# Row 0 of a two-layer graph kernel: seven opening products, chunks 2 and 3 split ahead of y's second and third block, and y's third block made after chunk 1

## What was changed

There are seven products of zeros in place of five. x's third block is loaded after chunk 2 and not after chunk 3. In row 0 ScalarE and VectorE take chunk 2, y's block 1, chunk 3, y's block 2; before, the order was y's block 1, chunk 2, chunk 3, chunk 4, y's block 2, chunk 5. TensorE makes y's block 2 between chunks 1 and 2 and not between chunks 2 and 3.

```diff
-FILLERS = 5
+FILLERS = 7
...
-            x_follows = {1: 1, 3: 2}
+            x_follows = {1: 1, 2: 2}
...
-                    if r == 0 and at < 2:
-                        round_y(at)
-                    if r == 0 and at >= 5 and at % 2 == 1:
+                    if r == 0 and at == 0:
+                        round_y(0)
+                    if r == 0 and at >= 7 and at % 2 == 1:
                         round_y(at // 2)
                     if not chunks[n].native:
                         round_chunk(n)
+                    if r == 0 and at in (2, 3):
+                        round_y(at - 1)
...
-                    if r == 0 and at < 2:
-                        rest_of_y(at)
-                    if r == 0 and at >= 5 and at % 2 == 1:
+                    if r == 0 and at == 0:
+                        rest_of_y(0)
+                    if r == 0 and at >= 7 and at % 2 == 1:
                         rest_of_y(at // 2)
...
                     if not chunks[n].native:
                         rest_of_chunk(n)
+                    if r == 0 and at in (2, 3):
+                        rest_of_y(at - 1)
...
-                    if n == 0:
-                        sum_y(1)
-                    if n == 2:
-                        sum_y(2)
+                    if n < 2:
+                        sum_y(n + 1)
```

## The computation

```python
x, adj            # (8192, 128) and (8192, 8192), float32; W1, W2 (128, 128); b1, b2 (128,)
h = relu(adj @ (x @ W1) + b1)
h = relu(adj @ (h @ W2) + b2)
out = layernorm(x + h, axis=-1)
```

## The kernel as it stood

| | before |
|---|---|
| time, median of 3 (lowest to highest) | 1453.94 us (1453.62 to 1454.6) |
| profiled execution: its time, its span | 1453.96 us, 1452.2 us |
| TensorE busy | 1441.9 us (99% of the span) |
| VectorE, ScalarE busy | 1050.4 us (72%), 870.7 us (60%) |
| chain that ended last | TensorE 99% |
| TensorE busy from 13 to 58.5 us | 45.14 of 45.5 us |
| DMA from 13 to 58.5 us | 393 GB/s, share 1.02 |

### One profiled run, no edit

The page is one execution under the profiler, slowest core; times in us unless marked ns, Lnnn a source line. Parts: engine busy times, 40 slices in busy tenths (PEclk is TensorE's granted clock), DMA queues, the critical chain, the costliest instruction groups (busy, mean ns, idle before and its releaser), DMA issues.

```text
span 1452.2 us, 16752 instructions
## 1 busy us (share of the span) xinstructions
PE 1441.9 (99%) x6438; PEld 1185.3 (82%) x6438; DVE 1050.4 (72%) x1030; ACT 870.7 (60%) x914; POOL 0.2 (0%) x4
## 2 busy tenths in 40 slices
PE   9999999999999999999999999999999999999998
PEld 7888888888888888888888888888888888888775
DVE  6888877777777776767667667667667667666887
ACT  5777766666565655555555555555555446545786
POOL 0000000000000000000000000000000000000000
PEclk9999999999999999999999999999999999999999
DMA  9998897879787887868878878868878788989996
GB/s 377 348 379 291 295 343 261 307 269 322 230 307 234 295 275 254 288 223 292 277 249 278 269 247 281 266 230 277 266 234 275 242 259 284 316 311 333 328 336 212
DMA packets 117150, 412.35 MB, mean 284 GB/s; under 512 B 13264, under 2 KB 13648, under 8 KB 117072
## 3 DMA queue, kind: packets, MB, share of 16 engines
q1 hardware_dynamic: 116928, 411.23, 82.5%
q10 hardware_dynamic: 144, 0.07, 0.0%
HBM read 407.05 MB, written 4.19 MB: 283 GB/s over the span
## 4 chain that ended last, share of the span: by engine, by line
PE 99%; DVE 0%; DMA 0%; ACT 0%; issue 0%; ACTq 0%
PE one L533 16%; PE one L535 16%; PE one L537 16%; PE again L537 8%; PE again L533 8%; PE again L535 8%; PE two L537 7%; PE two L535 7%; PE two L533 7%; PE again L529 2%; PE small L555 1%; PE small L544 1%; PE one L564 0%; DMA w_sb<-w 0%; PE one L529 0%; DVE a_lo L393 0%
## 5 line engine op out<-in xcount | busy, mean ns | idle before, releaser
L393 DVE TENSOR_TENSOR a_lo<-a_raw,a_hi 128x1024 fp32r<-128x1024 f32 x704 | 856.3, 1223 | 331.3 <-ACT a_hi L310 294.1
L310 ACT CAST a_hi<-a_raw 128x1024 fp32r<-128x1024 f32 x704 | 736.4, 1050 | 484.3 <-PE two L537 347.8
L533 PE MATMUL one<-a_hi,y_lo 128*128 128x512 f32 x1020 | 399.4, 392 | 1.3 <-DVE a_lo L393 1.3
L535 PE MATMUL one<-a_hi,y_hi 128*128 128x512 f32 x1020 | 397.0, 389 | 0.0
L537 PE MATMUL one<-a_lo,y_hi 128*128 128x512 f32 x1020 | 396.9, 389 | 0.0
L533 PEld LDWEIGHTS one<-a_hi,y_lo 128*128 128x128 f32 x1020 | 191.6, 188 | 40.7 <-issue 2.1
L537 PEld LDWEIGHTS one<-a_lo,y_hi 128*128 128x128 f32 x1020 | 191.5, 188 | 39.7
L535 PEld LDWEIGHTS one<-a_hi,y_hi 128*128 128x128 f32 x1020 | 191.6, 188 | 38.7
L533 PE MATMUL again<-a_hi,z_lo 128*128 128x512 f32 x544 | 219.3, 403 | 0.1
L537 PE MATMUL again<-a_lo,z_hi 128*128 128x512 f32 x544 | 212.0, 390 | 0.0
L535 PE MATMUL again<-a_hi,z_hi 128*128 128x512 f32 x544 | 211.8, 389 | 0.0
(11 more groups left out here) (46 smaller groups left out, 319.9 us busy)
## 6 DMA issues: line engine op xcount, KB each, us to landing
a_raw<-a_t SPq DMA_DIRECT2D x712, 512.0 KB, 5.0
z_place<-a_t SPq DMA_DIRECT2D x40, 512.0 KB, 5.0
side<-x_t SPq DMA_DIRECT2D x16, 256.0 KB, 7.9
x_again<-x_t SPq DMA_DIRECT2D x16, 256.0 KB, 5.3
y_place<-a_t SPq DMA_DIRECT2D x8, 512.0 KB, 6.0
out<-side SPq DMA_DIRECT2D x16, 256.0 KB, 5.6
w_sb<-w ACTq DMA_DIRECT2D x1, 64.0 KB, 3.4
w_sb<-w SPq DMA_DIRECT2D x1, 64.0 KB, 4.1
```

The lines of the kernel that those rows point to most:

```text
L310: nc.scalar.copy(hi(n), raw(n)).then_inc(a_hi_made, 1)
L393: nc.vector.tensor_tensor(lo(n), raw(n), hi(n), ALU.subtract).then_inc(a_lo_made, 1)
L533: nc.tensor.matmul(total(s), lo_of[:, c.kb, k], a_hi[:, split[n] % HI, t, :], start=begins, stop=False, skip_group_check=goes_on)
L535: nc.tensor.matmul(total(s), hi_of[:, c.kb, k], a_hi[:, split[n] % HI, t, :], start=False, stop=False, skip_group_check=goes_on)
```

## Measured

The edit hardly moved the run time (-0.13%).

| | before | after |
|---|---|---|
| time, median of 22 (lowest to highest) | 1453.99 us (1453.08 to 1454.78) | 1452.1 us (1451.53 to 1452.65) |
| ratio to before, 95% interval | | 0.9987 (0.9981 to 0.9992) |
| profiled execution: its time, its span | 1453.96 us, 1452.2 us | 1451.9 us, 1450.1 us |
| TensorE idle ahead of chunk 2 | 1.25 us | 0.41 us |

The kernel is 1.89 us (0.13%) faster, where 2.55 us were forecast.

A forecast was written before the change was run, and what follows sets the result against it. TensorE was taken as the limit, hardly stopping after 13.36 us. Gains of 1.5 us (clock) and 1.25 us (wait ahead of chunk 2), less 0.2 us of delay, made 2.55 us: 1451.4 us, 8 times in 10 between 1450.7 and 1452.9 us.

The forecast's parts named there:

- the outcome held likeliest: Whole kernel: a time within 0.2% of before, given a chance of 0.71; faster by over 0.2% had 0.27, slower 0.02.
- the earlier clock: Opening of row 0: TensorE's clock rises about 3 us earlier, near chunk 0's start; chunk 0 takes 1.9 us, 1.5 us gained.
- the second gain: Ahead of chunk 2: TensorE's idle 1.25 us is spent on y's third block (1.05 us); up to 1.25 us gained.
- the order of the splits: Ahead of chunk 2: the chunk is split while y's second block is still being made, part of the up to 1.25 us.
- the two gains: On TensorE in row 0: 1.5 us from the clock and up to 1.25 us from the wait ahead of chunk 2.
- chunk 4's slack: Chunk 3 arrives half a block's load later; chunk 4 still has some half a microsecond in hand, so no new wait.
- A delay of 0.2 us of y's first block: Ahead of chunk 0: two more products of zeros, 0.5 us each, fill the 0.67 us gap and cost some 0.2 us.
- the three terms: The sum in row 0: 1.5 us of clock, 1.25 us of wait ahead of chunk 2, less 0.2 us of delay.
- the slower end that was named: Row 0: clock unmoved, y held back a full 1 us, wait ahead of chunk 2 as long; about 1455 us, slower 0.02.
- the late clock: Part of the about 1455 us case, in row 0's opening: TensorE's clock rises where it did before; slower had chance 0.02.
- the full 1 us of delay by the zeros: Part of the about 1455 us case: the added products of zeros hold y back by a full 1 us; slower 0.02.

## Afterwards

### Why the prediction came out as it did

The forecast was 1451.4 us and the measured time is 1452.1 us, in the range given and within 0.2% of the time before, the outcome held likeliest. The direction was right, and so was the earlier clock; of the second gain the part with y's third block was right, while the order of the splits, with seven products, brought nothing that can be measured. The sum, 2.55 us against 1.89 us, was 0.66 us too large.

**The main cause.** Row 0 is where TensorE can be late, and behind it TensorE does not stop (45.50 of 45.5 us busy from 13 to 58.5 us). The change starts chunk 2, the first one that has to be split, 1.26 us sooner (12.10 against 13.36 us), and makes y's third block (block 2 of the diff), 0.89 us, ahead of it, in time that was a wait before. Together that is 2.15 us, of which 2.09 us are still there two chunks on and 2.1 us in the span of the profiled execution; the median of 22 gives 1.89 us. By parts: seven products with the old order were 0.96 us faster than the kernel before (a gain whose 95% interval just takes in none); with y's third block moved ahead as well, but y's second block still split ahead of chunk 2, the gain was 1.94 us; with chunk 2 split first in addition, the change itself, 1.89 us. So the zeros and the place of y's third block are worth about 1 us each, and the order of the two splits, on top of them, nothing that can be measured.

**The clock.** The prediction said that two more products of zeros close TensorE's break of 0.67 us ahead of y's first block, that the clock rises about 3 us sooner, and that chunk 0 takes 1.5 us less. The break closed, and chunk 0's four records took 2.12 us and not 3.41 us, a saving of 1.3 us. Over the traces: with seven products chunk 0 took 1.96 to 2.12 us in five kernels, with five it took 3.41, 2.40 and 3.19 us in three. With five products, and a break of 0.67 to 0.86 us, the rise fell within chunk 0 or at its end, at another place each time; with seven and no break it fell at chunk 0's start or ahead of it. Whether it is the closed break or the added work that brings the rise forward no run tells apart. The Trainium skill ("TensorE: Matmul & The Clock Gate", section "What's actually happening") says that "the default state is throttled, and activity releases the throttle", and that the point of the rise differs from run to run. The traces agree with both: chunk 0 took 1.96 to 2.12 us with more work ahead of it and 2.40 to 3.41 us with less, another time in each trace with five products.

**The step that failed: the two gains were added.** The sum took 1.5 us of clock and 1.25 us of wait as if both came off the end in full. For that chunk 2 would have had to be ready as soon as TensorE was, 11.69 us in the trace of the change (12.10 - 0.41). It is not: its load lands at 9.12 us, and 1.05 us of rounding, 1.23 us for its rest and 0.61 us for the rest of y's second block follow one after the other, which ends at 12.06 us however fast TensorE is. A faster TensorE only waits longer for it; 0.41 us of the 1.25 us remain. The runs of the halves say the same: the new order with five products gained 1.61 us and seven products in the old order 0.96 us, 2.57 us when added up, and both at once 1.89 us. The prediction looked at the order of the splits and at chunk 4's slack, and did not ask when chunk 2 arrives. That this is the cause was shown by a kernel that takes the load of chunk 1 out of the way and multiplies chunk 0's data in its place: chunk 2 was rounded from 8.71 us on, TensorE waited for nothing ahead of it, and the kernel was 2.49 us faster than before, nearly the 2.55 us of the forecast. There the two products of zeros are worth 1.04 us (1452.36 us with five, 1451.32 us with seven); with chunk 2's landing as it is they add only 0.3 us to the new order (1452.43 against 1452.1 us).

**The cost of the zeros.** A delay of 0.2 us of y's first block was put in the sum (two products of 0.5 us against a break of 0.67 us would have made it 0.33 us); the block began at 4.20 us with seven products and at 4.22 us with five, so there was none. The seven products took 3.35 us, not 3.5 us, and the weights had landed by the time they ended. In the traces the three terms are thus 1.3 us of clock, 0.84 us of wait and no delay, 2.1 us in all.

**What the prediction ruled out.** No wait took the gain back behind chunk 2: from 13 to 58.5 us TensorE was busy throughout. Of the slower end that was named (about 1455 us), one part did come: y's second block, now split behind chunk 2, is what ends TensorE's wait (its rest ends at 12.06 us). But the wait is 0.41 us and not as long as before, and neither the late clock nor the full 1 us of delay by the zeros came with it. Splitting y's second block first does not remove it: there the wait was 0.36 us, ended by chunk 2's rest, and the time was the same.

What stays open: how the 1.61 us that the new order brings with five products divide into the place of y's third block and the order of the splits. No run did one of them alone without the added zeros.

### What to carry to other kernels

Two gains that meet at the same instruction need not add: before summing them, find for that instruction when each of its inputs is ready, the load with its landing time first, and take the latest. Where the loads fill the queue from the start, as here, a faster engine may only reach the next landing sooner, and what is worth moving into the wait is work whose data are already there, here a block of y, whose share of x was loaded one place earlier for it. And an experiment that moves a load must put it where the queue has room, or its own delay hides part of the answer (2.30 against 2.49 us gained).

### What the runs showed of the hardware that was not expected

The column of the granted clock read 1.00 from 0 to 4 us and from 4 to 9 us in the trace of before, where chunk 0's records started 0.85 us apart (3.41 us for four) and chunk 1's, of the same shape, 0.43 us (1.88 us for four, with the tail of the last). By this ratio of two chunk 0 ran at 1.2 GHz, the lower of the two levels, and chunk 1 at 2.4 GHz. At the opening of this kernel the spacing of equal records told the level; that column did not.

The landings move too: chunk 2's rounding, which starts when it has landed, began at 9.14 us in the trace of the change and at 9.92 us in that with five products, with the same loads ahead of it; without chunk 1's load it began at 8.71 us with seven products and at 7.93 us with five. The weights landed 3.3 to 3.8 us behind their issue. Together with the moving rise of the clock this may be what spreads the single times over 1 to 2 us (1453.08 to 1454.78 us before); that was not shown, but a difference as small as that of the order of the splits is lost in the spread.
